# Half of the edge lines gathered in the sheaf layer instead of in attention

## The diff under test

Half of the lines (the first two quads of every attention block) are now gathered in the sheaf layer. In each of its first 55 batches GpSimd gathers four lines, for two blocks, and adds the offsets with two small sums; VectorE writes the marks by two small copies and the next indices by a third; SyncE stores the lines to a new tensor in memory, quad_lines. In attention SyncE loads these two lines per block by one plain transfer, two or more blocks ahead. GpSimd gathers the other two lines per block. The offsets of those are added by VectorE, from the float marks, and no longer by GpSimd.

```diff
+    quad_lines = dram("quad_lines", (NQ, 4 * RW))
...
+        NP2 = QB // 2
+        NBL = NBQ // NP2
...
+            line_at = [sbl(f"line_at{b}", [P, 2, NP2], I32) for b in range(2)]
+            line = [sbl(f"line{b}", [P, 2, NP2, 4, RW]) for b in range(2)]
...
+            def pairs(t, at):
+
+                v = t[:, at.cols(2 * QB)]
+                return v.rearrange("p (m q) -> p m q", q=QB)[:, :, 0:NP2] if len(v.shape) == 2 else v.rearrange(
+                    "p (m q) f -> p m q f", q=QB)[:, :, 0:NP2, :]
...
+                    def put_lines(at):
+                        turn_wait(e, s_mk, at.of(2, 2))
+                        turn_wait(e, s_ids_part, at.of(1, 1))
+                        turn_wait(e, s_ids, at.of(1, 1))
+                        e.dma_start(pairs(line_rows, at), line[at.b].rearrange("p m q n f -> p m q (n f)")).then_inc(s_lst[at.b], 16)
+
                     def step(at):
+
+                        if at.k < NBL:
+                            put_lines(at)
                         e.wait_ge(s_out, at.of(1, 1))
...
-                    walk(e, NB, sources, head=2)
+                    def lines(at):
+                        if at.k >= 2:
+                            turn_wait(e, s_at, at.of(1, -1))
+                            turn_wait(e, s_lst[at.b], at.half(16, 0))
+                        for m in range(2):
+                            for q in range(NP2):
+                                e.indirect_dma_start(out=line[at.b][:, m, q, :, :].rearrange("p n f -> p (n f)"), out_offset=None,
+                                                     in_=a["lines"], in_offset=indices(line_at[at.b][:, m, :], q)
+                                                     ).then_inc(s_ln[at.b], 16)
+
+                    def ids_of(at):
+                        turn_wait(e, s_ln[at.b], at.half(32 * NP2, 32 * NP2))
+                        for m in range(2):
+                            ids = line[at.b].bitcast(I32)[:, m, :, :, D + 2]
+                            e.tensor_tensor(ids, ids, void_src[:, bass.ds(at.of(2 * QB, m * QB), NP2), :],
+                                            ALU.add).then_inc(s_ids_part if m == 0 else s_ids, 1)
+
+                    def step(at):
+                        sources(at)
+                        if 0 < at.k <= NBL:
+                            ids_of(at.plus(-1))
+                        if at.k < NBL:
+                            lines(at)
+
+                    walk(e, NB, step, head=2, tail=8)
...
+                        ch.do(e.tensor_copy(line_at[b][:, :, :], pairs(edges_of, At(b))))
                     ch.sync()
                     e.sem_inc(s_one, 1)
                     e.sem_inc(s_vfree, 2)
+
+                    def fixed(at):
+
+                        e.wait_ge(s_ln[at.b], at.half(32 * NP2, 32 * NP2))
+                        for m in range(2):
+                            e.tensor_copy(line[at.b][:, m, :, :, D + 1],
+                                          void[:, bass.ds(at.of(2 * QB, m * QB), NP2), :]).then_inc(s_mk, 1)
+                        if at.k < NBL - 2:
+                            e.tensor_copy(line_at[at.b][:, :, :], pairs(edges_of, at.plus(2))).then_inc(s_at, 1)
 
...
                     def step(at):
+
+                        if at.k < NBL:
+                            fixed(at)
                         half_step(at, 0)
...
+                    def load(at):
+                        e.dma_start(line[at.b][:, 0:NP2, :, :].rearrange("p q n f -> p q (n f)"),
+                                    line_rows[:, bass.ds(at.of(QB, 0), NP2), :]).then_inc(s_line[at.b], 16)
+
+                    def load_next(at):
+
+                        for half in range(2):
+                            turn_wait(e, s_got[half][at.b], at.half(16 * EH, 16 * EH))
+                        turn_wait(e, s_turn, at.of(1, 1))
+                        load(at.plus(2))
+
+                    for k in range(2):
+                        load(At(k))
+                    for k in range(2):
+                        load_next(At(k))
+
...
                     def keep(at):
                         if at.k < NBQ - 1:
                             keep_tops(at.plus(1))
+                        if at.k < NBQ - 4:
+                            load_next(at.plus(2))
                         turn_wait(e, s_state, at.of(QB, QB + 2))
...
                     def sources(at, half):
 
                         if half == 0:
+                            turn_wait(e, s_line[at.b], at.half(16, 16))
+                        else:
                             turn_wait(e, s_ids, at.of(1, 1))
                         if at.k >= 2:
                             turn_wait(e, s_t, at.of(2 * QB, 2 - 3 * QB + QB * half))
@@ -2052,30 +2135,21 @@
                     def lines(at):
 
                         if at.k >= 2:
-                            for half in range(2):
-                                turn_wait(e, s_got[half][at.b], at.half(16 * EH, 0))
+                            turn_wait(e, s_got_b[at.b], at.half(16 * EH, 0))
                             turn_wait(e, s_turn, at.of(1, -1))
                             turn_wait(e, s_mk, at.of(1, -1))
                         turn_wait(e, s_at, at.of(1, 1))
-                        for q in range(QB):
-                            e.indirect_dma_start(out=line[at.b][:, q, :, :].rearrange("p n f -> p (n f)"), out_offset=None,
+                        for q in range(NP2):
+                            e.indirect_dma_start(out=line[at.b][:, NP2 + q, :, :].rearrange("p n f -> p (n f)"), out_offset=None,
                                                  in_=a["lines"], in_offset=indices(line_at[at.b], q)).then_inc(s_ln[at.b], 16)
-
-                    def ids_of(at):
-                        turn_wait(e, s_ln[at.b], at.half(16 * QB, 16 * QB))
-                        ids = line[at.b].bitcast(I32)[:, :, :, D + 2]
-                        e.tensor_tensor(ids, ids, void_src[:, at.cols(QB), :], ALU.add).then_inc(s_ids, 1)
 
                     def step(at):
                         sources(at, 0)
                         if at.k < NBQ - 1:
                             lines(at.plus(1))
                         sources(at, 1)
-                        if at.k < NBQ - 1:
-                            ids_of(at.plus(1))
 
                     lines(At(0))
-                    ids_of(At(0))
                     walk(e, NBQ, step, head=2)
 
...
                     def turned(at):
 
+                        turn_wait(e, s_line[at.b], at.half(16, 16))
                         turn_wait(e, s_mk, at.of(1, 1))
                         turn_wait(e, s_ids, at.of(1, 1))
...
                     def line_index(at):
 
                         if at.k >= 2:
-                            e.wait_ge(s_ln[at.b], at.half(16 * QB, 0))
-                        e.copy(line_at[at.b][:, :], edges_of[:, at.cols(QB)]).then_inc(s_at, 1)
+                            e.wait_ge(s_ln[at.b], at.half(16 * NP2, 0))
+                        e.copy(line_at[at.b][:, :], edges_of[:, bass.ds(at.of(QB, NP2), NP2)]).then_inc(s_at, 1)
 
                     def marks(at):
-                        e.wait_ge(s_ln[at.b], at.half(16 * QB, 16 * QB))
-                        e.copy(line[at.b][:, :, :, D + 1], void[:, at.cols(QB), :]).then_inc(s_mk, 1)
+                        e.wait_ge(s_ln[at.b], at.half(16 * NP2, 16 * NP2))
+                        e.copy(line[at.b][:, NP2:, :, D + 1], void[:, bass.ds(at.of(QB, NP2), NP2), :]).then_inc(s_mk, 1)
...
+                    def ids_of(at):
+
+                        e.wait_ge(s_ln[at.b], at.half(16 * NP2, 16 * NP2))
+                        ids = line[at.b].bitcast(I32)[:, NP2:, :, D + 2]
+                        e.scalar_tensor_tensor(out=ids, in0=void[:, bass.ds(at.of(QB, NP2), NP2), :], scalar=float(NP), in1=ids, op0=ALU.mult,
+                                               op1=ALU.add).then_inc(s_ids, 1)
...
                         n = forward(0)
+                        if at.k < NBQ - 2:
+                            ids_of(at.plus(2))
                         if more:
                             times(nxt, 1)
                         ch.wait(n)
...
+                    for k in range(2):
+                        ids_of(At(k))
                     for q in range(QB):
                         times(At(0), q)
```

More of the change, by code:

```diff
@@ L140, in gnn_kernel @@
         edges_of = sb("edges_of", [P, LQ], I32)
+        void_src = sb("void_src", [P, LQ, 4], I32)
         void = sb("void", [P, LQ, 4])
-        void_src = sb("void_src", [P, LQ, 4], I32)
         last_quad = sb("last_quad", [P, C], I32)
@@ L1527, in gnn_kernel @@
             s_z = seml(*(f"z{t}" for t in range(4)))
+            s_at, s_mk, s_ids, s_ids_part = seml("line_at", "mk", "ids", "ids_part")
+            s_ln, s_lst = (seml(f"{n}0", f"{n}1") for n in ("ln", "lst"))
+            line_rows = quad_lines.rearrange("(p l) f -> p l f", p=P)
```

(13 more changed lines are left out.)

## The computation

```
# sheaf layer: src, dst are the two ends of every edge
h = relu(reflection(x[src], x[dst])); F_s, F_d = householder(...)   # two 16-vectors per edge
msg_s, msg_d = coef * (-F_s^T F_d) x[dst],  coef * (transposed) x[src]
x = x + relu(h - scatter(msg_s, src) - scatter(msg_d, dst))

# attention layer
w_m = (efeat @ W_msg + b_msg).reshape(E, 16, 16)
w_a = (efeat @ W_attn + b_attn).reshape(E, 16, 16)
e1, e2 = w_m * feat[src][:, :, None], w_a * feat[src][:, :, None]
ex = exp(e2 - segment_max(e2, dst)[dst])
attn = ex / segment_sum(ex, dst)[dst]
x = x + segment_sum(e1 * attn, dst).sum(axis=1)
```

## Where the time went without the edit

| what | before |
|---|---|
| median time | 9872.73 us |
| the profiled execution: its time, its span | 9869.23 us, 9867.5 us |
| mean granted clock of TensorE in it | 0.869 |
| busy share of the span: TensorE, VectorE, ScalarE, GpSimd | 80%, 80%, 30%, 68% |
| packets of GpSimd's DMA queue | 197504, 119.78 MB |
| sheaf stretch 3400 to 6000 us: busy TensorE, VectorE, GpSimd | 2101.83, 2195.36, 1836.22 of 2600 us |
| attention stretch 6450 to 9600 us: busy TensorE, VectorE, GpSimd | 2635.66, 2667.33, 2456.64 of 3150 us |
| granted clock in either stretch | 0.89 |

### Profiler output for the unedited kernel

How to read it: one execution, slowest core, us unless ns; L and a number is a source line. 1 busy time by engine, 2 the same in 40 slices (tenths; PEclk the granted TensorE clock), 3 DMA queues, 4 the chain that set the end, 5 groups by cost and what they waited for, 6 DMA issues and landing times. The chain is left out here.

```text
span 9867.5 us, 142646 instructions
## 1 busy us (share of the span) xinstructions
PE 7922.7 (80%) x38796; PEld 4016.5 (41%) x39042; DVE 7939.1 (80%) x14574; ACT 2979.3 (30%) x5491; POOL 6720.8 (68%) x6345
## 2 busy tenths in 40 slices
PE   2799983999999638888888888388888888888885
PEld 2455541444444325555555555133333333333332
DVE  8766663889888659899998999388888888888887
ACT  8565660111111112222222222022222222222223
POOL 0577775566666667777777776477777777777775
PEclk9999995888888769999999999688888888888887
DMA  2222221111111111111111110122222222222224
GB/s 82 53 59 59 59 52 28 41 41 41 41 41 42 29 15 18 17 17 15 17 17 17 17 17 14 22 68 68 68 68 68 68 68 68 68 68 68 68 68 125
DMA packets 465107, 463.98 MB, mean 47 GB/s; under 512 B 176369, under 2 KB 364040, under 8 KB 464137
## 3 DMA queue, kind: packets, MB, share of 16 engines
q1 hardware_dynamic: 267401, 342.32, 10.8%
q0 software_dynamic: 197504, 119.78, 8.0%
HBM read 226.11 MB, written 235.54 MB: 47 GB/s over the span
## 5 line engine op out<-in xcount | busy, mean ns | idle before, releaser
L2049 POOL DMA_INDIRECT attn_got<-tab,attn_line x1760 | 2019.1, 1147 | 608.0 <-issue 499.4
L1583 POOL DMA_INDIRECT sheaf_got<-tab,sheaf_idx x1612 | 1841.9, 1143 | 731.9 <-issue 476.9
L1639 PE MATMUL sheaf_acc<-sheaf_hot_hi,sheaf_wide 128*128 128x392 bf16 x9672 | 1921.0, 348 | 304.2 <-DVE sheaf_hot_hi L1803 303.5
L2110 PE MATMUL attn_q<-attn_X,ident 128*128 128x512 f32 x3520 | 1786.9, 654 | 1.3 <-DVE attn_X L2275 1.3
L1639 PEld LDWEIGHTS sheaf_acc<-sheaf_hot_hi,sheaf_wide 128*128 128x128 bf16 x9672 | 960.2, 107 | 1082.3 <-issue 619.0
L1212 POOL DMA_INDIRECT nnconv_got<-tab,nnconv_idx x1116 | 1058.0, 948 | 370.0 <-issue 321.2
L2110 PEld LDWEIGHTS attn_q<-attn_X,ident 128*128 128x128 f32 x3520 | 701.4, 210 | 1136.9 <-issue 1136.9
L2243 DVE TENSOR_TENSOR attn_T<-attn_w,attn_got 128x1024 f32<-128x1024 f32 x880 | 1034.9, 1218 | 124.6 <-PE attn_w L2101 65.3
L704 POOL DMA_INDIRECT gcn_got<-tab,gcn_idx x868 | 852.2, 982 | 307.9 <-issue 258.9
L787 PE MATMUL gcn_acc<-gcn_hot,pieces 128*128 128x512 bf16 x3783 | 890.5, 393 | 72.4 <-DVE gcn_hot L724 55.2
L1803 DVE TENSOR_SCALAR sheaf_hot_hi<-sheaf_number,src_hi 128x784 bf16<-128x784 f16 x1612 | 700.2, 435 | 150.0 <-issue 88.7
(11 more groups left out here) (448 smaller groups left out, 12153.3 us busy)
## 6 DMA issues: line engine op xcount, KB each, us to landing
states<-attn_S SPq DMA_DIRECT2D x110, 1024.0 KB, 4.2
states<-attn_S SPq DMA_DIRECT2D x110, 512.0 KB, 3.0
attn_got<-tab,attn_line POOLq DMA_INDIRECT x1760, 2.4
sheaf_got<-tab,sheaf_idx POOLq DMA_INDIRECT x1612, 2.5
gcn_key<-src_key SPq DMA_DIRECT2D x62, 384.0 KB
gcn_blk<-src_blk SPq DMA_DIRECT2D x62, 384.0 KB
nnconv_got<-tab,nnconv_idx POOLq DMA_INDIRECT x1116
nnconv_key<-src_key SPq DMA_DIRECT2D x62, 256.0 KB
```

Of the source, the lines that this page charges most:

```text
L1583: e.indirect_dma_start(out=got[at.b][:, j, D:D + T2], out_offset=None, in_=tab[2], in_offset=indices(idx[at.b], j)).then_inc(s_got[j // JH ...
L1639: mm = e.matmul(pacc[k][:, 0:HH], wide[at.b][half][:, part, col, :], hot_hi[(at.b * J + j) % NR][:, k * HH:(k + 1) * HH], start=False, sto ...
L2049: e.indirect_dma_start(out=got[at.b][:, 4 * q + n, :], out_offset=None, in_=tab[3], in_offset=indices(ids[:, q, n, :], D + 2)).then_inc(s_ ...
L2110: e.matmul(to, ident[:, :], X[:, q, :, n, :], start=n == 0, stop=False)
```

## Expected

GpSimd was taken to bound attention before, VectorE after, with GpSimd bounding the sheaf layer too. Attention's gain of 345 us less the sheaf layer's loss of 215 us gave -130 us: 9740 us, range 9670 to 9820.

## On the chip

The edit saved 1.7% of the run time.

The changed kernel takes 9707.98 us (median) against 9869.52 us in the same comparison: the ratio is 0.9834, with a 95% interval of 0.9824 to 0.9844, so it is 1.7% faster. One of its executions, of 12754 us at a mean granted clock of 0.573, is left out of the ratio.

A forecast was written before the change was run, and what follows sets the result against it.

The forecast's parts named there:

- GpSimd bounds attention: Attention before the change: GpSimd's 20 gathers and sum of ids fill the whole block, 30.7 us together.
- VectorE becomes the bound: Attention after the change: VectorE, freed of two waits, sets blocks of 27.3 to 27.8 us, saving 310 to 365 us.
- a way to the other side: Attention: TensorE's lower clock or late gathers keep blocks at 29.5 us; sheaf batches pay 5 us; 10030 us; slower 0.08.
- The sheaf layer loses 3.9 us in each of 55 batches: Sheaf layer: 8 us of added gathers and sums exceed 4.1 us of waits, making GpSimd the bound; 215 us lost.
- The plain loads are small: Attention: plain loads are small beside the stores of states on their queue, asked for over a block ahead; no time given.

## Afterwards

### Why the prediction was right in its total, and where two of its steps missed

It forecast 9740 us (9670 to 9820), 130 us less than before. Measured were 9707.98 us, 162 us less. The way and the size came out, but the size in part by luck: the gain in attention was forecast 134 us too high (345 against 211 us) and the loss in the sheaf layer 169 us too high (215 against 46 us), and the two errors cancelled but for 35 us.

**The main cause.** The kernel got faster because GpSimd, the bound of attention, has two gathers and one sum less in each of 110 blocks: a block fell from 30.7 to 28.8 us, 211 us in all, and the sheaf layer's added work gave back 46 us. Both sides are shown apart. The sheaf part alone, with the old attention, made the kernel slower, 9913.2 against 9875.5 us. The sum moved to VectorE alone brought it to only 9822.6 us, with GpSimd's gathers and their issue filling 2372 of 2400 us. The lines moved, with the sum of the other two left on GpSimd, gave 9535 and 9537 us in two executions, and 9689 and 9692 us in two others. It is the moved lines that bring the gain.

**GpSimd bounds attention: right.** The forecast added up GpSimd's 16 + 4 gathers and its sum to the whole block, 30.7 us. In the changed kernel it waits 1.7 us a block for VectorE, and VectorE for none of its gathers.

**VectorE becomes the bound, at 27.3 to 27.8 us a block, 310 to 365 us saved: missed by about 130 us.** The block took 28.8 us. The forecast removed VectorE's waits for the state and the weights and let no other appear. TensorE, no longer held by GpSimd's sum, ran ahead into a wait of 3.9 us for VectorE, its granted clock fell behind it (0.76 and 0.62 in two such stretches, that is partly at the lower level of 1.2 GHz), and the slowed products stand ahead of the weights that VectorE needs: 1.9 us of waiting a block. Before the change the clock fell as well, behind the wait for GpSimd's sum, but then GpSimd set the pace. With four spare products in TensorE's wait, 3.6 us of matmuls of constant tiles whose result nobody reads, the clock stayed at 1.00, VectorE's wait went, a block took 27.2 us and the kernel 9536.7 us. With two, TensorE still waited 2.6 us a block, the clock stayed at 1.00 all the same, and the kernel took 9560.7 us. So the 27.3 us were the right bound for VectorE, and the clock was what kept the kernel from it. The forecast named TensorE's lower clock only as a way to the other side, with a block of 29.5 us, and gave it no part in its sum. The Trainium skill, in "TensorE: Matmul & The Clock Gate", section "Why this matters for your kernels", asks for matmuls that stay back-to-back, and says that with a long DMA wait between every matmul TensorE goes cold. The trace of the changed kernel agrees, though its waits are for VectorE and come once a block: behind waits of 3.81 and 3.98 us its products took 4.99 and 5.86 us, where the same ones take 3.70 us at full clock.

**The sheaf layer loses 3.9 us in each of 55 batches, 215 us: missed, it lost 46 us (38 us when run alone).** That GpSimd becomes the bound there was right: its waits fell from 255.0 to 17.9 us. The size was wrong because the prices were not those of the sheaf layer: that of a line gather was taken from attention, and that of a small sum from no row. In the sheaf layer a line gather took 1.02 + 0.27 us, not 1.51, and a small sum 0.24 us, not 1.0. Thus 5.6 us were added to a batch, not 8.0, against 4.1 us of waits; and as the slack is subtracted from the added work, an error of 2.4 us in the work became one of more than half in the loss. A smaller part is the other gathers, which took 1119 instead of 1143 ns, 0.6 us a batch.

**The plain loads are small: right.** Two waits for them show in attention, 12.3 us in all for GpSimd, beside one of TensorE at its start, 108.5 us, where TensorE waited for its weights for 107.7 us before the change.

### What to carry to other kernels

When work is moved out of a bound stage into the slack of another, its price there is the added work less the slack: a difference of two near numbers, so take each price from the stage where the work will run. When a wait is removed from TensorE, look for the wait that it runs into next and at what stands behind it: a clock that falls ahead of the products which the bounding engine needs costs that engine directly, and the same fall where there was slack cost nothing that shows here (9536.7 us with it, 9536.7 us at full clock). Where the idle stretch can't be removed, a few spare products in it can pay, as long as they fit: four took 171 us off, eight lost 68 us.

### What the runs showed of the hardware that was not expected

- The length of one wait does not tell whether the clock falls. With two spare products in the wait TensorE still waited 2.55 and 2.68 us and stayed at 1.00; with the lines moved and the sum left on GpSimd it waited 2.01 us, ahead of the four transposes that turn the lines, and ran at 0.76 in the 7 us from 8011 us on.
- GpSimd's gathers of sources took 1146 ns in the mean before, 1210 ns after, 1098 ns with eight spare products and 1204 ns with four. VectorE's busy share does not order these means: it was 85%, 90%, 88% and 95%. The Trainium skill says, in "GPSIMD Engine Reference", section "Specifications", that GpSimd shares its interfaces to SBUF with VectorE, with contention where VectorE's instructions have two SBUF inputs. No run here took such instructions away alone, so what lengthens the gathers stays open.
- GpSimd's small sum took 811 ns on 16 elements in attention and 453 ns on 8, with only half of the lines left there, but 266 ns on 8 elements in the sheaf layer: the size alone can account for the first step only.
